# The y path of a chunked state-space layer: POOL's multiply moved behind the next xsd, D times x folded into a VectorE step, tanh of x in its own buffer

## The chip, the cores and the metric
One core of a Trainium2 chip runs the whole program. The metric is the time of one execution on the device in microseconds. Engines: TensorE (PE), VectorE (DVE), ScalarE (ACT), GpSimd (POOL), and SyncE (SP), which here only issues transfers.

## The reference, cut to what matters
Two blocks on 1024 tokens (2 sequences of 512), each followed by a residual and a layer norm: a state-space mixer (128 heads of 64, 8 groups, state 128) and a gated MLP with low-rank additions. The change is in the mixer:
```
gate, xBC, dt = split(hidden @ in_proj_w.T)
xBC = silu(conv4(xBC) + conv_b);   x, B, C = split(xBC)
dt  = softplus(dt + dt_bias);      xs = x * dt
Y_diag = einsum(Gm * L, xs)        # L: decays inside a chunk, Gm = C B^T
Y_off  = C, carried states, exp(A_cumsum)
y = (Y_diag + Y_off) + D * x
y = y * silu(gate)                 # then a norm over each group of 1024 channels
out = y @ out_proj_w.T
```
The kernel writes silu(v) as (1 + tanh(v/2)) * v/2, the halves being folded into the weights or into a later scale.

## The kernel before, in words
The 8192 inner channels are 64 tiles of 128 (two heads each), 8 tiles to a group. All 1024 tokens stand on the free axis, in 8 chunks of 128. A loop runs over the groups; in it a loop `j` runs over tiles 1 to 7 of the group, the last tile is written out behind the loop, and then come the group's output products, chunk by chunk (`out_chunk`). The loops exist once on each engine, and the order on an engine is the order of its code; semaphores connect them. Nothing is planned by a scheduler.

One tile, by what each engine does:
- TensorE: projects x into `px` and z into `pz` (24 products of 512 columns each: high and low parts), turns x (`turn`), multiplies the states (`states`, needs `xsd`), the diagonal part (`diag`, needs L times G and `xs`) into `pd`, and the carried part (`off`).
- VectorE: L times G in two steps (L1023), `xs` = x times dt (L1029), three taps of the convolution of the next x into `u` (L989), five steps of the recurrence over chunks (L1045 to L1056), silu of x (L1002), silu of z (L1011), `y_carried` into e2 (L1068) and `y_direct` (L1062), which adds `pd` to `yt`.
- ScalarE: first tap (L736), high part of the x weights (L725), `skip`, which writes D times x into `yt` (L791) once POOL has finished with the old one, the output weights (L795, L797), the exponential of e2 (L785, needs its load), tanh of x (L749), high part of the z weights (L730), tanh of z (L760), then the decays L of the next tile (16 ramps L769, the small ones L775 and L778, two exponentials L781).
- POOL: `xsd` (L293), low parts of the weights (L1374, L1379, L1384), the exponents (L1389, L1393), and `gated`: it adds e2 to `yt` (L1402), releases e2, and multiplies y, which holds silu of z, by `yt` (L1406).
- SP: per tile the two weight loads, Ab (the cumulated decays, broadcast over the partitions; waits for the small decays), the two halves of e2 (wait for `e2_free`), and the output weights (wait for L1384). The issues stand in this order in one queue.

In the names of rows, `e` is e2. tanh of x is written into `xT`, the buffer that the silu of x then overwrites and that TensorE turns; tanh of x therefore waits for the turn of the tile before.

## Time and profile before
| | before |
|---|---|
| median of 3 runs | 1940.11 us (1937.33 to 1944.26) |
| span of the profiled execution | 1940.0 us |
| PE busy | 1792.6 us (92%) |
| DVE busy | 1506.6 us (78%) |
| ACT busy | 1150.4 us (59%) |
| POOL busy | 786.9 us (41%) |
| chain that ended last, by engine | PE 38%, issue 22%, DVE 15%, ACT 10%, DMA 7%, POOL 6% |
| largest line of that chain | DMA e<-acum_scr 7% |

Shares are of the span. A matmul's record overlaps the next one's, so the busy time of PE is more than the time from start to start. "issue" is time in which an engine waited for nothing that the profile shows. A row of a timeline shows the start, the time from there to the end (of all instructions merged in it, where it ends in x2 or more), engine, line, operation and tiles, and in brackets how long the engine was idle ahead of it and for whom.

### The profile page before, as it was taken

What the parts mean: (1) busy time and instruction counts of PE and PEld (TensorE: products, weight loads), DVE (VectorE), ACT (ScalarE), POOL (GpSimd) and SP (SyncE); (2) the same over time, 40 slices, a digit from 0 to 9 for tenths busy, and PEclk for the clock granted to TensorE, in tenths of its full rate; (3) what the DMA queues carried; (4) which work ended last, traced back from release to release, by engine and by line L of the source; (5) the groups of instructions that cost most, each with busy time, mean ns of one, the idle gap of its engine ahead of it and who ended that gap; (6) DMA issues with size and microseconds to landing.
All of it is one profiled execution on the core that took longest, in us unless ns stands there. A gap on an engine that the chain in (4) does not pass through costs nothing.

```text
span 1940.0 us, 33260 instructions
## 1 busy us (share of the span) xinstructions
PE 1792.6 (92%) x10359; PEld 1486.4 (77%) x10359; DVE 1506.6 (78%) x1505; ACT 1150.4 (59%) x2125; POOL 786.9 (41%) x696
## 2 busy tenths in 40 slices
PE   5998999899998999899989999999989998699998
PEld 4777787778877787778777877778777877578877
DVE  7888868887887868886898688886888688884444
ACT  2687737773777547773878377654777377632221
POOL 1365215541555135531664155513553165333310
PEclk8999999999999999999999999999999999899999
DMA  4334214330434033411433043403342143302210
GB/s 143 120 122 122 66 44 132 111 114 5 133 100 143 19 91 107 137 65 43 130 113 114 5 134 112 132 16 92 115 128 65 44 136 108 96 11 72 77 32 38
DMA packets 68294, 173.98 MB, mean 90 GB/s; under 512 B 9168, under 2 KB 20720, under 8 KB 60080
## 3 DMA queue, kind: packets, MB, share of 16 engines
q1 hardware_dynamic: 68272, 173.69, 29.7%
q8 instruction: 13, 0.21, 0.0%
q14 instruction: 9, 0.07, 0.0%
HBM read 171.04 MB, written 2.62 MB: 90 GB/s over the span
## 4 chain that ended last, share of the span: by engine, by line
PE 38%; issue 22%; DVE 15%; ACT 10%; DMA 7%; POOL 6%; DVEq 1%; SPq 1%; ACTq 1%; POOLq 0%
DMA e<-acum_scr 7%; ACT L L769 4%; PE pd L538 4%; PE pd L540 4%; PE pd L539 4%; DVE u L989 3%; PE px L439 3%; PE px L441 3%; PE px L440 3%; POOL yt L1402 3%; PE pz L439 3%; PE pz L440 3%; PE pz L441 3%; PE pw L504 2%; DVE ysum L1097 2%
## 5 line engine op out<-in xcount | busy, mean ns | idle before, releaser
L1023 DVE TENSOR_TENSOR L<-L,G 128x1024 f32<-128x1024 f32 x128 | 272.3, 2166 | 117.9 <-ACT L L781 117.9
L769 ACT ACTIVATE L<-Ab,a_col 128x128 f32<-128x128 f32 x1024 | 306.4, 390 | 13.1 <-POOL a_col L1389 8.8
L989 DVE SCALAR_TENSOR_TENSOR u<-px,convx,u 128x1022 f32<-128x1022 f32 (+2 forms) x216 | 275.3, 1274 | 19.1 <-DVE u L989 9.9
L439 PE MATMUL pz<-hT_hi,wz_hi 128*128 128x512 f32 (+1 forms) x664 | 274.2, 413 | 0.9 <-DVE u L989 0.9
L439 PE MATMUL px<-hT_hi,wx_hi 128*128 128x512 f32 (+1 forms) x664 | 267.8, 403 | 0.9 <-DVE u L989 0.8
L441 PE MATMUL pz<-hT_hi,wz_lo 128*128 128x512 f32 (+1 forms) x664 | 261.4, 394 | 0.0
L441 PE MATMUL px<-hT_hi,wx_lo 128*128 128x512 f32 (+1 forms) x664 | 261.3, 393 | 0.0
L440 PE MATMUL pz<-hT_lo,wz_hi 128*128 128x512 f32 (+1 forms) x664 | 260.2, 392 | 0.0
L440 PE MATMUL px<-hT_lo,wx_hi 128*128 128x512 f32 (+1 forms) x664 | 259.9, 391 | 0.0
L1379 POOL TENSOR_TENSOR wz_lo<-wz_raw,wz_hi 128x512 fp32r<-128x512 f32 x73 | 116.2, 1592 | 258.4 <-ACT wz_hi L730 258.4
L538 PE MATMUL pd<-wo_hi,y_hi 128*128 128x512 f32 x512 | 204.5, 399 | 2.1 <-DVE y_lo L1085 2.1
L540 PE MATMUL pd<-wo_hi,y_lo 128*128 128x512 f32 x512 | 200.6, 392 | 0.0
L539 PE MATMUL pd<-wo_lo,y_hi 128*128 128x512 f32 x512 | 200.4, 391 | 0.0
L504 PE MATMUL pw<-xsd,B_tok 128*128 128x128 f32 x768 | 110.8, 298 | 92.8 <-POOL xsd L293 87.9
L293 POOL TENSOR_TENSOR xsd<-xs,w_st 128x384 f32<-128x384 f32 x126 | 101.8, 829 | 227.8 <-DVE xs L1029 227.8
L785 ACT ACTIVATE e<-e 128x1024 f32<-128x1024 f32 x64 | 67.7, 1057 | 209.0 <-DMA e<-acum_scr 209.0
L504 PEld LDWEIGHTS pw<-xsd,B_tok 128*128 128x128 f32 x768 | 99.0, 205 | 117.7 <-POOL xsd L293 112.0
L1458 POOL TENSOR_TENSOR rstd<-ms,halfneg 128x1 f32<-128x1 f32 x64 | 35.1, 549 | 329.2 <-DVE ms L1103 329.2
L1406 POOL TENSOR_TENSOR y<-y,yt 128x1024 f32 x56 | 148.9, 2660 | 15.9 <-POOL yt L1402 15.9
L441 PEld LDWEIGHTS pz<-hT_hi,wz_lo 128*128 128x128 f32 (+1 forms) x664 | 125.1, 188 | 29.1
L441 PEld LDWEIGHTS px<-hT_hi,wx_lo 128*128 128x128 f32 (+1 forms) x664 | 124.9, 188 | 28.9
L439 PEld LDWEIGHTS px<-hT_hi,wx_hi 128*128 128x128 f32 (+1 forms) x664 | 125.2, 189 | 25.1 <-issue 1.0
(167 smaller groups left out, 3798.6 us busy)
## 6 DMA issues: line engine op xcount, KB each, us to landing
Ab<-acum_scr SPq DMA_DIRECT2D x64, 1024.0 KB, 8.5
e<-acum_scr SPq DMA_DIRECT2D x128, 256.0 KB, 7.3
wx_raw<-in_wpair SPq DMA_DIRECT2D x73, 256.0 KB, 3.0
wz_raw<-in_wpair SPq DMA_DIRECT2D x73, 256.0 KB, 3.1
wo_raw<-in_wo SPq DMA_DIRECT2D x64, 256.0 KB, 2.6
wx_raw<-in_w1T SPq DMA_DIRECT2D x10, 256.0 KB, 2.9
wz_raw<-in_w3T SPq DMA_DIRECT2D x10, 256.0 KB, 2.9
wo_raw<-in_w2T SPq DMA_DIRECT2D x10, 256.0 KB, 2.9
```

What stands on the lines that cost most here:

```text
L439: e.matmul(ps[0:rows, b, :], w_hi[:, k, 0:rows], hT_hi[:, k, t], start=(k == 0), stop=False)
L440: e.matmul(ps[0:rows, b, :], w_hi[:, k, 0:rows], hT_lo[:, k, t], start=False, stop=False)
L441: mm = e.matmul(ps[0:rows, b, :], w_lo[:, k, 0:rows], hT_hi[:, k, t], start=False, stop=(k == KH - 1))
L504: mm = e.matmul(pw_st[:, b, c, :], B_tok[:, b, c, :], xsd[:, b, c, :], start=True, stop=True)
L538: e.matmul(po[:, r, :], y_hi[:, r, k, :], wo_hi[:, k, :], start=(k == 0), stop=False)
L539: e.matmul(po[:, r, :], y_hi[:, r, k, :], wo_lo[:, k, :], start=False, stop=False)
L540: mm = e.matmul(po[:, r, :], y_lo[:, r, k, :], wo_hi[:, k, :], start=False, stop=(k == TPG - 1))
L769: a = e.activation(L[:, h, c, :], Ab[:, h, c * P:(c + 1) * P], ACT.Relu, bias=a_col[:, c, h:h + 1], scale=-1.0)
L989: e.scalar_tensor_tensor(u3[:, :, back:LEN], ps[:, :, 0:LEN - back], w(TAPS - 1 - back), u3[:, :, back:LEN], ALU.mult, ALU.add).then_inc(s ...
L1023: e.tensor_tensor(L[:, h, :, :], L[:, h, :, :], G[:, :, :], ALU.mult).then_inc(gl_ok, 1)
L1379: e.tensor_tensor(wz_lo[:, :, :], wz_raw[:, :, :], wz_hi[:, :, :].bitcast(F32), ALU.subtract).then_inc(wz_lo_ok, 1)
L1406: e.tensor_tensor(y[:, ds(k, 1), :], y[:, ds(k, 1), :], yt[:, :].unsqueeze(1), ALU.mult).then_inc(y_ok, 1)
```

## The change
- ScalarE's `skip` is gone. `y_direct` on VectorE now computes xT times D plus `pd` into `yt` in one scalar-tensor-tensor step; it waits for `pe_diag` and for `y_ok` of the tile before.
- tanh of x is written to `thx`, which lies over the first half of `y_lo`; it no longer waits for the turn, and stands ahead of the exponential of e2 in the loop. The silu of x on VectorE reads `thx` and `u` and takes over the wait for the turn.
- VectorE's order in the loop is now recurrence, `y_direct`, silu of z, silu of x, `y_carried`.
- POOL's `gated` is split: `summed` adds e2 to `yt` and releases e2; then comes `xsd` of the next tile, and only then the multiply by y.

VectorE's loop body from the recurrence on, before (S is the state, e is e2, pd the diagonal product):
```order
L1056 TENSOR_TENSOR S<-S,pw 128x2x128
L1002 SCALAR_TENSOR_TENSOR xT<-xT,u 128x1024
...
L1011 SCALAR_TENSOR_TENSOR y<-y,pz 128x1024
L1068 TENSOR_TENSOR e<-e,pw 128x2x384
L1062 TENSOR_TENSOR yt<-yt,pd 128x1024
```
and after:
```order
L1053 TENSOR_TENSOR S<-S,pw 128x2x128
...
L1059 SCALAR_TENSOR_TENSOR yt<-xT,D_sb,pd 128x1024
...
L1008 SCALAR_TENSOR_TENSOR y<-y,pz 128x1024
L999 SCALAR_TENSOR_TENSOR xT<-thx,u 128x1024
L1066 TENSOR_TENSOR e<-e,pw 128x2x384
```
The direct part moved from last to first, the two silus changed places, and the carried part is now last.

POOL's loop body, before (it goes round from the last row to the first):
```order
L293 TENSOR_TENSOR xsd<-xs,w_st 128x384 x2
...
L1374 TENSOR_TENSOR wx_lo<-wx_raw,wx_hi 128x512
...
L1379 TENSOR_TENSOR wz_lo<-wz_raw,wz_hi 128x512
...
L1384 TENSOR_TENSOR wo_lo<-wo_raw,wo_hi 128x512
L1402 TENSOR_TENSOR yt<-yt,e 128x2x384
...
L1406 TENSOR_TENSOR y<-y,yt 128x1024
```
and after:
```order
L1372 TENSOR_TENSOR wx_lo<-wx_raw,wx_hi 128x512
...
L1377 TENSOR_TENSOR wz_lo<-wz_raw,wz_hi 128x512
...
L1382 TENSOR_TENSOR wo_lo<-wo_raw,wo_hi 128x512
L1400 TENSOR_TENSOR yt<-yt,e 128x2x384
L295 TENSOR_TENSOR xsd<-xs,w_st 128x384 x2
...
L1407 TENSOR_TENSOR y<-y,yt 128x1024
```
xsd of the next tile now stands between the two halves of `gated`.

The diff, cut to its core:
```diff
@@ -117,6 +117,9 @@
         e2 = sb("e2", [P, CH, P], stack=mix)
         y = sb("y", [P, TPG, TOK], stack=mix)
         y_hi = sb("y_hi", [P, 2, TPG, P], F32R, stack=mix)
+        early = ExitStack()
+        thx = sb("thx", [P, TOK], stack=early)
+        early.close()
         y_lo = sb("y_lo", [P, 2, TPG, P], F32R, stack=mix)
         wo_hi = sb("wo_hi", [P, TPG, HID], F32R, stack=mix)
         wo_lo = sb("wo_lo", [P, TPG, HID], F32R, stack=mix)
@@ -742,11 +744,12 @@
                 e.activation(u[:, :].rearrange("p (b t) -> p b t", b=BATCH), pz[:, :, :], ACT.Identity,
                              bias=convc[:, ds(g, 1), TAPS], scale=convc[:, ds(g, 1), TAPS - 1]).then_inc(tap0c, 1)
 
-            def tanh_x(m, n, n_g):
+            def tanh_x(m, q=None):
                 e.wait_ge(taps, done(3 * (m + 1)))
-                e.wait_ge(pe_t, done(n))
-                e.wait_ge(pe_g, done(n_g))
-                e.activation(xT[:, :], u[:, :], ACT.Tanh).then_inc(th_x, 1)
+                e.wait_ge(x_ok, done(m))
+                if q is not None:
+                    e.wait_ge(pe_out, done(q))
+                e.activation(thx[:, :], u[:, :], ACT.Tanh).then_inc(th_x, 1)
 
             def tanh_c(g):
                 e.wait_ge(tapsc, done(3 * (g + 1)))
@@ -783,12 +786,6 @@
             def decay_start(n):
                 e.wait_ge(s_e2, 16 * HPT * (n + 1))
                 e.activation(e2[:, :, :], e2[:, :, :], ACT.Exp).then_inc(e2_ok, 1)
-
-            def skip(n, m):
-
-                e.wait_ge(x_ok, done(m + 1))
-                e.wait_ge(y_ok, done(n))
-                e.activation(yt[:, :], xT[:, :], ACT.Copy, scale=D_sb[:, ds(n, 1)]).then_inc(y_skip, 1)
 
             def wo_split(n, k):
                 e.wait_ge(s_wo, 16 * (n + 1))
@@ -818,7 +815,7 @@
             def split_base():
                 e.wait_ge(m_par, 16)
                 e.wait_ge(pe_t, done(TILES))
-                e.wait_ge(y_skip, done(TILES))
+                e.wait_ge(y_diag, done(TILES))
                 e.activation(base[:, :], base_raw[:, :], ACT.Copy).then_inc(m_bhi, 1)
 
             def split_fac(i):
@@ -856,14 +853,14 @@
             split_z(1)
             e.wait_ge(par_ok, done(2))
             first_tap(0, 0)
-            tanh_x(0, 0, 0)
+            tanh_x(0)
             first_tap_c(0)
             tanh_c(0)
             first_tap(1, 1)
             split_x(2)
             split_z(2)
             tanh_z(1, 0, 0)
-            tanh_x(1, 0, 1)
+            tanh_x(1)
             decay_args(0)
             decay_exps(0)
 
@@ -873,10 +870,9 @@
                     m, n = m0 + 1 + j, n0 + j
                     first_tap(m, g + 1)
                     split_x(m + 1)
-                    skip(n - 1, m - 1)
                     wo_split(n - 1, j - 1)
+                    tanh_x(m)
                     decay_start(n - 1)
-                    tanh_x(m, n, g + 1)
                     split_z(m + 1)
                     tanh_z(m, j, g * CH)
                     decay_args(n)
@@ -886,11 +882,10 @@
                     first_tap(m, g + 1)
                 if not last:
                     split_x(m + 1)
-                skip(n - 1, m - 1)
                 wo_split(n - 1, TPG - 1)
                 decay_start(n - 1)
                 if not last:
-                    tanh_x(m, n, g + 1)
+                    tanh_x(m)
                     split_z(m + 1)
                 prepare_early(g * CH, n - 1)
                 if last:
@@ -918,7 +913,7 @@
                 if not last:
                     split_z(m + 2)
                     tanh_z(m + 1, 0, (g + 1) * CH)
-                    tanh_x(m + 1, n, g + 2)
+                    tanh_x(m + 1, (g + 1) * CH - 1)
 
             with e.Fori(0, GROUPS - 1) as g:
                 group(g, False)
@@ -997,9 +992,11 @@
                 e.wait_ge(tap0c, done(g + 1))
                 add_taps(pz, lambda i: convc[:, ds(g, 1), i], tapsc, 3 * g, which)
 
-            def silu_x(m):
+            def silu_x(m, n):
                 e.wait_ge(th_x, done(m + 1))
-                e.scalar_tensor_tensor(xT[:, :], xT[:, :], 1.0, u[:, :], ALU.add, ALU.mult).then_inc(x_ok, 1)
+                e.wait_ge(pe_t, done(n))
+                e.wait_ge(y_diag, done(n))
+                e.scalar_tensor_tensor(xT[:, :], thx[:, :], 1.0, u[:, :], ALU.add, ALU.mult).then_inc(x_ok, 1)
 
             def silu_c(g):
                 e.wait_ge(th_c, done(g + 1))
@@ -1058,8 +1055,9 @@
             def y_direct(n):
 
                 e.wait_ge(pe_diag, done(n + 1))
-                e.wait_ge(y_skip, done(n + 1))
-                e.tensor_tensor(yt[:, :], yt[:, :], pd[:, :, :].rearrange("p c n -> p (c n)"), ALU.add).then_inc(y_diag, 1)
+                e.wait_ge(y_ok, done(n))
+                e.scalar_tensor_tensor(yt[:, :], xT[:, :], D_sb[:, ds(n, 1)], pd[:, :, :].rearrange("p c n -> p (c n)"),
+                                       ALU.mult, ALU.add).then_inc(y_diag, 1)
 
             def y_carried(n):
                 e.wait_ge(pe_off, done(n + 1))
@@ -1156,7 +1154,7 @@
             taps_x(0, (2,))
             e.wait_ge(pe_cum, done(2))
             e.tensor_copy(a_tok[:, :, :], pw[:, :, :]).then_inc(dt_cp, 1)
-            silu_x(0)
+            silu_x(0, 0)
             taps_c(0)
             silu_c(0)
             take_b(0)
@@ -1217,17 +1215,17 @@
                 e.wait_ge(gl_ok, done(n0 * HPT))
                 e.tensor_tensor(G[:, :, :], pw[:, :, :], triu.unsqueeze(1).to_broadcast([P, CH, P]),
                                 ALU.mult).then_inc(g_ok, 1)
-                silu_x(m0 + 1)
+                silu_x(m0 + 1, n0)
                 with e.Fori(1, TPG) as j:
                     m, n = m0 + 1 + j, n0 + j - 1
                     times_g(n, g)
                     x_dt(n)
                     taps_x(m)
                     recur(n)
-                    silu_x(m)
+                    y_direct(n)
                     silu_z(n + 1, j)
+                    silu_x(m, n + 1)
                     y_carried(n)
-                    y_direct(n)
                 m, n = m0 + TPG + 1, n0 + TPG - 1
                 if last:
                     x_dt(n)
@@ -1245,7 +1243,7 @@
                     low_base()
                     low_fac(0)
                 if not last:
-                    silu_x(m)
+                    silu_x(m, n + 1)
                 y_carried(n)
                 gate_last(n)
                 if not last:
@@ -1393,7 +1391,7 @@
                 e.tensor_tensor(w_exp[:, :, :], Ab[:, :, P - 1::P].rearrange("p h c -> p c h"), a_col[:, :, :],
                                 ALU.subtract).then_inc(wexp_ok, 1)
 
-            def gated(n, k):
+            def summed(n):
 
                 e.wait_ge(y_diag, done(n + 1))
                 e.wait_ge(e2_off, done(n + 1))
@@ -1402,6 +1400,9 @@
                 e.tensor_tensor(yk, yk, ev, ALU.add).then_inc(y_add, 1)
                 e.wait_ge(y_add, done(n + 1))
                 e.sem_inc(e2_free, 1)
+
+            def gated(n, k):
+                e.wait_ge(y_add, done(n + 1))
                 e.wait_ge(z_ok, done(n + 1))
                 e.tensor_tensor(y[:, ds(k, 1), :], y[:, ds(k, 1), :], yt[:, :].unsqueeze(1), ALU.mult).then_inc(y_ok, 1)
 
@@ -1435,17 +1436,28 @@
             def group(g, last):
                 m0, n0 = g * (TPG + 1), g * TPG
                 low_z(m0 + 2)
-                with e.Fori(1, TPG) as j:
+                x_decayed(e, n0)
+
+                def tile(j, decayed=True):
                     m, n = m0 + 1 + j, n0 + j
-                    x_decayed(e, n - 1)
                     low_x(m + 1)
                     exponents(n)
                     low_z(m + 1)
                     low_o(n - 1, j - 1)
+                    summed(n - 1)
+                    if decayed:
+                        x_decayed(e, n)
                     gated(n - 1, j - 1)
+
+                if last:
+                    with e.Fori(1, TPG - 1) as j:
+                        tile(j)
+                    tile(TPG - 1, False)
+                else:
+                    with e.Fori(1, TPG) as j:
+                        tile(j)
                 m, n = m0 + TPG + 1, n0 + TPG
                 if not last:
-                    x_decayed(e, n - 1)
                     low_x(m + 1)
                     low_z(m + 1)
                     exponents(n)
```

## Rows read from the trace of the kernel before

**Rows 1.** Timeline of SP, the e2 loads: start us, length us, queue, line, tiles.
```profile
86.80 1.61 SPq L351 DMA_DIRECT2D e<-acum_scr  x2
...
199.97 0.52 SPq L351 DMA_DIRECT2D e<-acum_scr  x1
...
757.77 1.17 SPq L351 DMA_DIRECT2D e<-acum_scr  x2
...
1558.93 1.34 SPq L351 DMA_DIRECT2D e<-acum_scr  x2
...
1651.89 1.17 SPq L351 DMA_DIRECT2D e<-acum_scr  x2
...
1670.84 1.14 SPq L351 DMA_DIRECT2D e<-acum_scr  x2
```

**Rows 2.** Timeline of ScalarE: first and last e2 exponential counted, and one tile.
```profile
95.26 1.06 ACT L785 ACTIVATE e<-e 128x1024 f32<-128x1024 f32 x1 [2.66 <-DMA e<-acum_scr]
...
748.78 1.06 ACT L785 ACTIVATE e<-e 128x1024 f32<-128x1024 f32 x1 [4.54 <-DMA e<-acum_scr]
749.75 1.04 ACT L749 ACTIVATE xT<-u 128x1024 f32<-128x1024 f32 x1
750.70 0.61 ACT L730 ACTIVATE wz_hi<-wz_raw 128x512 fp32r<-128x512 f32 x1
751.22 1.00 ACT L760 ACTIVATE y<-pz 128x1024 f32 x1
752.12 4.79 ACT L769 ACTIVATE L<-Ab,a_col 128x128 f32<-128x128 f32 x16
...
766.99 1.06 ACT L785 ACTIVATE e<-e 128x1024 f32<-128x1024 f32 x1 [3.92 <-DMA e<-acum_scr]
...
1662.07 1.06 ACT L785 ACTIVATE e<-e 128x1024 f32<-128x1024 f32 x1 [4.91 <-DMA e<-acum_scr]
```

**Rows 3.** Timeline of VectorE: a group's first tile, one loop tile, one contended.
```profile
702.47 2.36 DVE L1023 TENSOR_TENSOR L<-L,G 128x1024 f32<-128x1024 f32 x2
...
752.37 1.22 DVE L1011 SCALAR_TENSOR_TENSOR y<-y,pz 128x1024 f32 x1 [0.32 <-ACT y L760]
753.51 0.95 DVE L1068 TENSOR_TENSOR e<-e,pw 128x768 f32<-128x768 f32 x1
...
758.12 3.18 DVE L1023 TENSOR_TENSOR L<-L,G 128x1024 f32<-128x1024 f32 x1 [2.53 <-ACT L L781]
762.35 1.21 DVE L1029 TENSOR_TENSOR xs<-pw,dt_tok 128x1024 f32<-128x1024 f32 x1
763.48 1.27 DVE L989 SCALAR_TENSOR_TENSOR u<-px,convx,u 128x1022 f32<-128x1022 f32 x1
...
769.42 1.22 DVE L1002 SCALAR_TENSOR_TENSOR xT<-xT,u 128x1024 f32<-128x1024 f32 x1
...
984.82 5.11 DVE L1023 TENSOR_TENSOR L<-L,G 128x1024 f32<-128x1024 f32 x2 [1.25 <-ACT L L781]
```

**Rows 4.** Timeline of POOL, the same loop tile.
```profile
753.16 1.30 POOL L1384 TENSOR_TENSOR wo_lo<-wo_raw,wo_hi 128x512 f32 x1
755.67 1.85 POOL L1402 TENSOR_TENSOR yt<-yt,e 128x768 f32<-128x768 f32 x1 [1.20 <-DVE yt L1062]
757.81 2.40 POOL L1406 TENSOR_TENSOR y<-y,yt 128x1024 f32 x1 [0.28 <-POOL yt L1402]
763.64 1.61 POOL L293 TENSOR_TENSOR xsd<-xs,w_st 128x384 f32<-128x384 f32 x2 [3.43 <-DVE xs L1029]
```

**Rows 5.** Timeline of TensorE: a group's end, and one loop tile.
```profile
650.07 0.38 PE L545 MATMUL pw<-const,ysum 128*128 128x2 f32 x2 [1.63 <-DVE ysum L1097]
...
752.09 0.48 PE L439 MATMUL px<-hT_hi,wx_hi 128*128 128x512 f32 x1
...
765.31 1.60 PE L504 MATMUL pw<-xsd,B_tok 128*128 128x128 f32 x12 [1.76 <-POOL xsd L293]
...
770.92 0.48 PE L439 MATMUL px<-hT_hi,wx_hi 128*128 128x512 f32 x1
```

More of the change, by code:

```diff
@@ L207, in build @@
         e2_ok = sem("e2_ready")
-        y_skip = sem("y_skip_written")
         yhi_ok = sem("y_hi_ready")
```

2 lines of the change are left out of this document (1 added, 1 removed).

## The prediction

> **What bounds the kernel now.** I read the table of engines and slices first (TensorE is 92% busy and no other engine over 78%, which looks like a TensorE-bound kernel), then the chain that ended last, whose largest entry inside a group is not a matmul but the load of e2 (`DMA e<-acum_scr`). So I took the timelines of one tile of the j loop, queue by queue.
>
> The loop's beat is the issue of the two e2 loads by SP [rows 1]. In each of the 8 groups I take the span from the second tile's issue to the eighth's, six intervals: 199.97 - 86.80 = 113.17 us in the first, 1670.84 - 1558.93 = 111.91 us in the last; the 8 spans sum to 907.0 us, or 18.90 us for each of 48 intervals. The other 1033 us (each group's first interval, its output products, the start, the MLP) are treated as fixed until the end of the sum.
>
> What fills 18.9 us? TensorE could go round in less: its x products start at 752.09 and again at 770.92, 18.83 us later, and 1.76 us of that is the wait ahead of the states for POOL's xsd [rows 5]. Its floor is about 17.0 us. The beat is set by a ring through four queues:
> 1. e2 issue to ScalarE's exponential of it, called D. From 757.77 to 766.99 it is 9.22 us; for the first of the 48 it is 95.26 - 86.80 = 8.46 us, for the last 1662.07 - 1651.89 = 10.18 us, over all 48 the mean is 9.32 us [rows 1, 2].
> 2. ScalarE from there, in its queue's order: exp of e2, tanh of x, split of z, tanh of z, 16 ramps of L (starts at 748.78, 749.75, 750.70, 751.22 and 752.12), the small decays [rows 2]; SP waits for the decays before it issues Ab and then e2. From the exponential at 748.78 to the next e2 issue at 757.77 is 8.99 us. So one interval is D + 8.99 = 18.3 us with a D of 9.3. I call this ring A.
>
> A second ring makes many intervals longer, and it is on VectorE. In the loop the two L times G products take from 758.12 to 762.35, 4.23 us; outside it, with POOL idle, the same two take 2.36 us [rows 3]. In the loop they start 0.31 us after POOL's y times yt (757.81, 2.40 us, so until 760.21), and 762.35 - 760.21 is 2.14 us, the uncontended length: VectorE stood still until POOL was done [rows 3, 4]. Where VectorE starts first, its pair costs even 5.11 us [rows 3], the row at 984.82, since POOL gets in between the two. From the exponential of e2 to L times G is 758.12 - 748.78 = 9.34 us; with 5.04 us for the pair, 1.13 us for xs (762.35 to 763.48), three taps (3 x 1.27 and about 0.3 us of waits between them, 4.1 us), the next tanh of x waits for the taps, and the exponential stands one ScalarE step of 0.97 us ahead of it: 9.34 + 5.04 + 1.13 + 4.1 - 0.97 + 0.1 = 18.7 us whatever D is [rows 2, 3].
>
> **The change part by part.** Times below count from an e2 issue as zero, with D = 9.3.
>
> *tanh of x into its own buffer.* It no longer has to wait for the turn of the old xT and goes ahead of the e2 exponential, into time in which ScalarE waits for the DMA (3.92 us of idle before the row at 766.99 [rows 2]). It needs the taps' end, which I place at 7.6 (below), so it ends at 8.6, ahead of 9.3. That takes 750.70 - 749.75 = 0.95 us out of ring A: D + 8.04. If the cover went (taps over 0.7 us later) the surplus would be paid in full.
>
> *D times x leaves ScalarE.* One 128x1024 pass there goes, some 1.1 us, but it stood before the DMA wait as well: worth nothing now. VectorE's add becomes a scalar-tensor-tensor with one operand in PSUM. Its nearest row is the silu of z, which is the same kind of step: 1.22 us [rows 3], as the taps of the same kind are 1.27. Bounds: 0 more than the add, at most a second pass, +1.2 us. I take 0. It moves ahead of the silus, directly behind the recurrence, where it waits for the diagonal product; that ends at about 9.6, and the step ends at 10.9, before tanh of z is there (12.1). So even +1.2 us would be covered.
>
> The Trainium skill, "Vector Engine (DVE) Microarchitecture Reference", "Points that are easy to get wrong", says that a scalar-tensor-tensor with two non-bf16 SBUF sources runs at half throughput. y_direct has one of its two in PSUM, so it would stay at 1.2 us; the silu of x has both in SBUF, and by the rule it would take some 2.4 us. The trace disagrees: it takes 1.22 us at 769.42 [rows 3], as long as the silu of z. By the rule ring B would be 1.2 us longer and nothing gained.
>
> *POOL's y times yt goes behind the next tile's xsd.* This is what frees VectorE. L times G then starts behind `summed` and finds POOL idle: 2.3 us instead of 4.2 to 5.0. Placed in time: the first half of L is ready 9.34 - 0.95 = 8.39 after the exponential, i.e. at D + 8.39 - 17.8 = -0.1 for the next issue's clock; L times G 0.1 to 2.4, xs to 3.5, taps to 7.6. `summed` ended 0.24 before the issue (755.67 + 1.85 = 757.52, issue 757.77 [rows 1, 4]), so the two miss each other by about 0.3 us. Bounds on that: 0, or 1.85 us of blocking if they meet. I take 0.
> POOL behind it: xsd 3.6 to 5.2 (1.61), y times yt to 7.7 (2.40), the split of x and the exponents to about 9.7, all before wz_hi is there (9.3 + 0.97 + 0.52 + 0.1 = 10.9). The moved multiply thus runs beside the taps, whose second operand is in PSUM, and costs nothing; it is done at 7.7 and y_direct, which now waits for it, starts at 9.7. TensorE gets xsd at 5.2 and has its z products behind it at about 4.4, so its wait shrinks from 1.8 to 0.8 us; nothing queued there is late.
>
> *The order silu z, silu x, y_carried.* This makes the ring that I expect to bind, B: exp of e2 0.97, split of z 0.52, tanh of z and the hop to VectorE (751.22 to 752.37) 1.15, silu z 1.14, then silu x. It has two operands in SBUF, and POOL's wo_lo (1.30, started 2.9 after the exponential, so until 4.2) is still running when silu x could start at 3.8: 0.4 us of blocking, read off the same way as above. Then silu x 1.14, y_carried 0.95 and the hop 0.1, `summed` 1.85, issue 0.24. Sum: 0.97 + 0.52 + 1.15 + 1.14 + 0.4 + 1.14 + 1.05 + 1.85 + 0.24 = 8.46 [rows 2 to 4]. Bounds on the blocking: 0 to 1.3 us. So an interval is D + 8.46, against D + 8.04 for A. ScalarE and VectorE together (exp of e2, L, L times G, xs, taps, tanh x) give 8.39 + 2.3 + 1.13 + 4.1 + 1.0 = 17.0 at least, as does TensorE.
>
> On the meeting of the two engines the Trainium skill, "SBUF — State Buffer", "Who interferes with whom", has a rule: one of the two engines holds the shared pair for a whole instruction, whichever was first, and a VectorE instruction with at most one SBUF input is never in it. The rows of 758.12 and 757.81 agree. By a bandwidth that the two share instead, the multiply would push the taps' end back by some 1.2 us (half of its 2.40), tanh of x would end 0.5 us behind D, and half of the gain would go.
>
> **Sum.** 9.32 + 8.46 = 17.8 us, against 18.90: 1.1 us in each of 48 intervals, 53 us. A few short Ds meet the 17.0 floor, which takes back some 3 us: 50 us. A group's first interval hangs on TensorE's turn and diagonal product, not on D, and the same steps follow them: 0. In the last tile of a group everything on TensorE comes 1.6 us earlier, but the first chunk's squares wait for a ScalarE chain that starts with the e2 exponential, and TensorE already waits 1.63 us there [rows 5], the row at 650.07: 0. Own time of the profiled execution 1940.0 - 50 = **1890 us**. Its span equals the median of the runs (1940.1), so no offset is applied.
>
> **Rivals.**
> *TensorE becomes the bound.* For: the floor of 17.0 is near. Against: it needs D below 8.5 on average. If silu x is never blocked and D falls because Ab is issued further ahead of e2: 48 x 1.9 = 91 us, 1849 us.
> *The e2 load eats the gain.* Four loads and e2 share the queues, and the same bytes come in a shorter time. For: D is 8.46 us in one row and 10.18 us in another for the same bytes [rows 1, 2]. If D grows by half of what is won: 48 x 0.5 = 24 us gained, 1916 us.
> *The half clock at the group's end.* TensorE's wait for the first squares grows from 1.6 to about 3.2 us. If the clock falls to 1.2 GHz behind it, each group repays up to 1.7 us: 1890 + 14 = 1904 us.
> *Slower: L times G stays slow.* If its length in the loop comes from something else than POOL's multiply (ScalarE writing L, the Ab load), the new order has tanh of x directly in front of the e2 exponential, in a ring that nothing relaxes: 8.39 + 4.23 + 1.13 + 4.1 + 1.0 = 18.9 us with the short form, 19.7 with 5.04. It decides from an average of 4.3 us on; midway, 19.3 - 18.9 = 0.4 us, 48 x 0.4 = 19 us: 1959 us. Against: the row at 702.47 and the arithmetic of 760.21.
> *Nothing changes.* The gain in the loop is paid back by meetings of `summed` and L times G (1.1 us each time): 1937 us.
>
> **How the numbers follow.** Forecast 0.50, TensorE bound 0.12, load eats half 0.15, half clock 0.10, slower 0.07, nothing 0.06. The 80% range leaves out the far ends of the first and of the slower rival: 1860 to 1922 us. About 0.3% (6 us) is what a measurement of this kernel can tell from no change. Faster by more: 0.87; within: 0.06; slower: 0.07.
>
> **What the changed profile would show.** L times G at 2.3 to 2.4 us for the pair and no POOL row beside it; the silu of x at up to 1.6 us; e2 issues 17.8 us apart, with ScalarE's idle before the exponential near 0.7 us since tanh x now stands in it; TensorE's wait before the states 0.8 us; taps still 1.27 us beside y times yt. It is wrong if the pair stays above 4 us, if y_direct waits for POOL instead of for the diagonal, or if D moves by more than 0.5 us.

## The result, and the profile after

The changed kernel takes 1853.37 us (median of 4 runs, 1843.0 to 1865.0); the kernel before, timed beside it, takes 1942.18 us (1937.33 to 1946.04). The ratio is 0.9543, with a 95% interval of 0.9496 to 0.959: 4.6% faster. The forecast was 1890 us in a range of 1860 to 1922, so the sign was right and the gain was under-estimated: 50 us were forecast and 85.4 came in the spans of the profiled executions (1940.0 before, 1854.6 after). The result lies below the range.

The page's table of engines, the chain that ended last (by engine, then by line), the group of L times G, and the e2 load's row among the DMA issues (times, KB, median us from issue to landing), all of the kernel after:
```profile
PE 1776.3 (96%) x10359; PEld 1481.9 (80%) x10359; DVE 1394.6 (75%) x1505; ACT 1076.6 (58%) x2061; POOL 737.6 (40%) x696
...
PE 60%; DVE 12%; issue 11%; DMA 5%; POOL 5%; ACT 5%; DVEq 1%; ACTq 0%; SPq 0%; POOLq 0%
PE px L441 5%; PE px L443 5%; PE px L442 5%; PE pz L441 5%; PE pz L443 5%; PE pz L442 5%; DMA e<-acum_scr 5%; PE pd L540 5%; PE pd L542 4%; PE pd L541 4%; PE pd L517 3%; PE pw L527 3%; DVE u L984 3%; PE pw L506 3%; POOL yt L1400 2%
...
L1020 DVE TENSOR_TENSOR L<-L,G 128x1024 f32<-128x1024 f32 x128 | 153.1, 1237 | 121.1 <-ACT L L784 121.1
...
e<-acum_scr SPq DMA_DIRECT2D x128, 256.0 KB, 6.6
```
TensorE's share of the chain went from 38% to 60%, "issue" from 22% to 11%, and the e2 load is no longer the largest line. The mean L times G went from 2166 to 1237 ns over 128 instructions; it was 272.3 us of VectorE and is 153.1. That row is the part of the mechanism that was foreseen. The last row is the part that was not: an e2 load's median landing time was 7.3 us before.

**The same tile.** Four timelines of the kernel after, for comparison with [rows 1 to 4]. SP:
```profile
742.14 1.17 SPq L353 DMA_DIRECT2D e<-acum_scr  x2
755.07 0.34 SPq L360 DMA_DIRECT2D wo_raw<-in_wo  x1
756.06 0.33 SPq L323 DMA_DIRECT2D wx_raw<-in_wpair  x1
756.64 0.33 SPq L327 DMA_DIRECT2D wz_raw<-in_wpair  x1
758.15 0.33 SPq L347 DMA_DIRECT2D Ab<-acum_scr  x1
759.03 1.17 SPq L353 DMA_DIRECT2D e<-acum_scr  x2
```
ScalarE:
```profile
749.71 1.06 ACT L752 ACTIVATE thx<-u 128x1024 f32<-128x1024 f32 x1 [3.66 <-DVE u L984]
750.67 1.04 ACT L788 ACTIVATE e<-e 128x1024 f32<-128x1024 f32 x1
```
VectorE:
```profile
742.14 2.36 DVE L1020 TENSOR_TENSOR L<-L,G 128x1024 f32<-128x1024 f32 x2 [2.25 <-ACT L L784]
744.41 1.22 DVE L1026 TENSOR_TENSOR xs<-pw,dt_tok 128x1024 f32<-128x1024 f32 x1
745.55 1.28 DVE L984 SCALAR_TENSOR_TENSOR u<-px,convx,u 128x1022 f32<-128x1022 f32 x1
746.98 2.69 DVE L984 SCALAR_TENSOR_TENSOR u<-px,convx,u 128x1020 f32<-128x1020 f32 x2 [0.16 <-DVE u L984]
...
751.88 1.28 DVE L1059 SCALAR_TENSOR_TENSOR yt<-xT,D_sb,pd 128x1024 f32<-128x1024 f32 x1 [0.23 <-PE pd L517]
753.29 1.22 DVE L1008 SCALAR_TENSOR_TENSOR y<-y,pz 128x1024 f32 x1
754.43 1.50 DVE L999 SCALAR_TENSOR_TENSOR xT<-thx,u 128x1024 f32<-128x1024 f32 x1
...
759.04 2.36 DVE L1020 TENSOR_TENSOR L<-L,G 128x1024 f32<-128x1024 f32 x2 [2.23 <-ACT L L784]
```
POOL:
```profile
745.71 1.62 POOL L295 TENSOR_TENSOR xsd<-xs,w_st 128x384 f32<-128x384 f32 x2 [3.80 <-DVE xs L1026]
747.29 2.38 POOL L1407 TENSOR_TENSOR y<-y,yt 128x1024 f32 x1
...
753.55 1.31 POOL L1382 TENSOR_TENSOR wo_lo<-wo_raw,wo_hi 128x512 f32 x1
756.95 1.85 POOL L1400 TENSOR_TENSOR yt<-yt,e 128x768 f32<-128x768 f32 x1 [2.09 <-DVE e L1066]
```
The e2 issues are 759.03 - 742.14 = 16.89 us apart. The multiply (747.29) stands beside the second and third tap and nothing of POOL stands beside L times G. The exponential of e2 has no wait on the DMA in this tile: tanh of x waited 3.66 us for the taps and the exponential follows it 8.53 us after its load's issue, by when the data are there. In [rows 2] the same instruction waited 4.54 us for the DMA.

**Where the time went.** Counted as the prediction does, six e2-issue intervals in each of 8 groups, the 48 intervals sum to 907.0 us before and 821.7 us after: 18.90 and 17.12 us each. Outside them it is 1940.0 - 907.0 = 1033.0 and 1854.6 - 821.7 = 1032.9 us. The whole gain is 48 x 1.78 us. In the 48 intervals D, from issue to exponential, averages 9.32 us before and 8.72 after, and ScalarE waited for the DMA in all 48 before and in 15 of 48 after. The load itself came earlier still: from the first issue to the landing of both halves it took 9.30 us before and 8.09 after, in the mean of the 48, and where it had landed first, tanh of x held the exponential. The waits of the kernel after, whole span (us, times, longest), in ScalarE's two lines and TensorE's:
```profile
ACT thx L752 <- DVE u L984: 214.6, 59, 16.7
...
ACT e L788 <- DMA e<-acum_scr: 40.8, 23, 5.5
...
PE pw L506 <- POOL xsd L295: 8.1, 13, 1.1
```
and of the kernel before:
```profile
ACT e L785 <- DMA e<-acum_scr: 209.0, 58, 6.0
...
PE pw L504 <- POOL xsd L293: 87.9, 56, 3.2
```
ScalarE's idle time did not go away: it changed its releaser from the DMA to VectorE's taps.

**What takes 16.9 us.** A ring through ScalarE and VectorE, read off the timelines above: exponential to L times G 759.04 - 750.67 = 8.37, L times G 744.41 - 742.14 = 2.27, xs 745.55 - 744.41 = 1.14, taps and their hand-overs 749.71 - 745.55 = 4.16, tanh of x 750.67 - 749.71 = 0.96; together 16.90. Both of its hand-overs have a wait (L times G 2.23 us for ScalarE, tanh of x 3.66 us for VectorE), which is how a ring looks when neither engine is full. TensorE's own round in that window, from the first x product at 736.34 to the next at 753.07, is 16.73 us:
```profile
736.34 0.48 PE L441 MATMUL px<-hT_hi,wx_hi 128*128 128x512 f32 x1
...
753.07 0.48 PE L441 MATMUL px<-hT_hi,wx_hi 128*128 128x512 f32 x1
```
So two limits stood within 0.2 us of each other. In six of the 8 groups the first of the six intervals is 16.67 to 16.68 us long, which is TensorE's length; the 33 intervals whose exponential did not wait for the load average 16.86, and the 15 others 17.69. Which of the limits holds, and why D fell, is what the runs had to tell.

### The profile page after: what moved, and what is told of

Its sections match the earlier page's. It is cut to its first block, busy times and chain, and to the rows that moved or that the text cites. A ratio compares the mean times of both kernels' runs of the same rounds, so it can differ in the third digit from the quotient of the medians.

```text
span 1854.6 us, 33250 instructions
## 1 busy us (share of the span) xinstructions
PE 1776.3 (96%) x10359; PEld 1481.9 (80%) x10359; DVE 1394.6 (75%) x1505; ACT 1076.6 (58%) x2061; POOL 737.6 (40%) x696
## 4 chain that ended last, share of the span: by engine, by line
PE 60%; DVE 12%; issue 11%; DMA 5%; POOL 5%; ACT 5%; DVEq 1%; ACTq 0%; SPq 0%; POOLq 0%
PE px L441 5%; PE px L443 5%; PE px L442 5%; PE pz L441 5%; PE pz L443 5%; PE pz L442 5%; DMA e<-acum_scr 5%; PE pd L540 5%; PE pd L542 4%; PE pd L541 4%; PE pd L517 3%; PE pw L527 3%; DVE u L984 3%; PE pw L506 3%; POOL yt L1400 2%
## 5 line engine op out<-in xcount | busy, mean ns | idle before, releaser
L984 DVE SCALAR_TENSOR_TENSOR u<-px,convx,u 128x1022 f32<-128x1022 f32 (+2 forms) x216 | 275.7, 1276 | 19.1 <-DVE u L984 9.9
L1020 DVE TENSOR_TENSOR L<-L,G 128x1024 f32<-128x1024 f32 x128 | 153.1, 1237 | 121.1 <-ACT L L784 121.1
L752 ACT ACTIVATE thx<-u 128x1024 f32<-128x1024 f32 x72 | 76.2, 1058 | 214.6 <-DVE u L984 214.6
L1377 POOL TENSOR_TENSOR wz_lo<-wz_raw,wz_hi 128x512 fp32r<-128x512 f32 x73 | 95.0, 1301 | 154.8 <-ACT wz_hi L732 154.8
L1400 POOL TENSOR_TENSOR yt<-yt,e 128x768 f32<-128x768 f32 x56 | 103.6, 1850 | 123.5 <-DVE e L1066 123.5
L442 PEld LDWEIGHTS px<-hT_lo,wx_hi 128*128 128x128 f32 (+1 forms) x664 | 125.1, 188 | 24.8
L441 PEld LDWEIGHTS pz<-hT_hi,wz_hi 128*128 128x128 f32 (+1 forms) x664 | 125.0, 188 | 22.7 <-DVE u L984 1.1
```

The costliest lines, as they stand in the source:

```text
L441: e.matmul(ps[0:rows, b, :], w_hi[:, k, 0:rows], hT_hi[:, k, t], start=(k == 0), stop=False)
L442: e.matmul(ps[0:rows, b, :], w_hi[:, k, 0:rows], hT_lo[:, k, t], start=False, stop=False)
L984: e.scalar_tensor_tensor(u3[:, :, back:LEN], ps[:, :, 0:LEN - back], w(TAPS - 1 - back), u3[:, :, back:LEN], ALU.mult, ALU.add).then_inc(s ...
L1020: e.tensor_tensor(L[:, h, :, :], L[:, h, :, :], G[:, :, :], ALU.mult).then_inc(gl_ok, 1)
L1377: e.tensor_tensor(wz_lo[:, :, :], wz_raw[:, :, :], wz_hi[:, :, :].bitcast(F32), ALU.subtract).then_inc(wz_lo_ok, 1)
L1400: e.tensor_tensor(yk, yk, ev, ALU.add).then_inc(y_add, 1)
```

## Experiments

Twelve kernels ran. Each ratio is to the kernel before on the same chip, with its 95% interval.

### Do the three parts need each other?

Kernel 1, the multiply put back in front of x_decayed, all else as changed:
```diff
                     summed(n - 1)
+                    gated(n - 1, j - 1)
                     if decayed:
                         x_decayed(e, n)
-                    gated(n - 1, j - 1)
```


> The changed kernel, but POOL multiplies y by yt directly behind the sum and computes xsd of the next tile after it, as before the change; everything else stays changed. Theory (the multiply meets L times G, and one engine waits for the other's whole instruction): the L times G pair goes back from 2.3 us to 4.2 or more, and since tanh of x now stands in front of the e2 exponential, the ring of ScalarE and VectorE is 16.9 + 1.9 to 2.7 = 18.8 to 19.6 us a tile: time 1935 to 1975 us. Rival (the gain is ScalarE's, from tanh and D times x leaving its path): the tile stays below 17.9 us and the time below 1895 us.

Measured: 1959.41 us, ratio 1.0099 (1.0077 to 1.0122). VectorE and POOL in its timeline:
```profile
761.16 4.88 DVE L1020 TENSOR_TENSOR L<-L,G 128x1024 f32<-128x1024 f32 x2 [1.56 <-ACT L L784]
```
```profile
761.96 3.00 POOL L1407 TENSOR_TENSOR y<-y,yt 128x1024 f32 x1 [0.34 <-POOL yt L1400]
```
The pair starts first, POOL comes in 0.8 us later, and both are long: 4.88 us where 2.36 is the length alone, 3.00 where 2.38 is. The loop's interval is 19.28 us and none of the 48 waits for the DMA. The mean L times G is 2228 ns. This is what was expected of a multiply that meets L times G.

Kernel 2, the kernel before with POOL's new order alone (`summed`, x_decayed, `gated`); the skip product stays on ScalarE:
```diff
+                    summed(n - 1)
+                    if decayed:
+                        x_decayed(e, n)
                     gated(n - 1, j - 1)
```


> The kernel before with only POOL's order changed: sum, xsd of the next tile, multiply. D times x stays on ScalarE, where it waits for that multiply (done about 7.5 us after the e2 issue), 1.15 us, then the output weights' two passes of 1.35 us, so the e2 exponential starts at 10.1 us instead of 9.3, and tanh of x follows it. Theory: L times G falls to 2.4 us, but the e2 exponential waits for ScalarE's own queue: tile 10.1 + 8.99 = 19.1 us, time 1940 to 1960 us, no gain: the two parts of the change need each other. Rival (L times G alone sets the loop): tile 17.3 us, time 1865 us.

Measured: 1985.69 us, 1.0237 (1.0214 to 1.0259); interval 19.36 us. L times G is fast here too (mean 1229 ns), yet the kernel is slower than before. ScalarE's timeline says why:
```profile
762.27 1.15 ACT L791 ACTIVATE yt<-xT,D_sb 128x1024 f32<-128x1024 f32 x1 [5.14 <-POOL y L1409]
```
D times x writes yt, which the moved multiply still reads. ScalarE waits 5.14 us for it, with the e2 exponential queued behind. The time is 26 us above the expected 1940 to 1960: the interval is 0.26 us longer than the 19.1 expected, and 21.5 us lie outside the 48 intervals (1983.9 - 929.4 = 1054.5 us, where it was 1033.0), which the expectation left alone.

Kernel 3, the changed kernel with D times x back on ScalarE:
```diff
                     split_x(m + 1)
+                    skip(n - 1, m - 1)
                     wo_split(n - 1, j - 1)
...
-                e.scalar_tensor_tensor(yt[:, :], xT[:, :], D_sb[:, ds(n, 1)], pd[:, :, :].rearrange("p c n -> p (c n)"),
-                                       ALU.mult, ALU.add).then_inc(y_diag, 1)
+                e.tensor_tensor(yt[:, :], yt[:, :], pd[:, :, :].rearrange("p c n -> p (c n)"), ALU.add).then_inc(y_diag, 1)
```


> The changed kernel, but D times x is ScalarE's again, ahead of the output weights, and waits for POOL's multiply, which now ends 7.5 us after the e2 issue. Theory: 7.6 + 1.05 (D times x) + 1.5 (output weights) + 0.95 (tanh) = 11.1 us until the e2 exponential instead of 8.5, so a tile of 11.1 + 8.36 = 19.5 us, time 1965 to 1975 us, slower than before the change. Rival (one pass of 1.1 us in ScalarE's idle time is free): 1853 us, or at most 1.1 us a tile, 1906 us.

Measured: 1985.09 us, 1.0237 (1.0203 to 1.027); interval 19.38 us. Its list of waits (us, times, longest):
```profile
ACT yt L795 <- POOL y L1415: 281.4, 56, 5.1
```
281.4 / 56 = 5.0 us in every tile. The interval is near the expected 19.5; the time is 10 us above the expected 1965 to 1975, with 1052.6 us outside the 48 intervals. The prediction priced "D times x leaves ScalarE" at nothing for what it removes; what it does is to make the multiply's new place possible.

Kernel 4, tanh of x in its own buffer and in its new place, and VectorE's new order; POOL's order and D times x undone:
```diff
+                    skip(n - 1, m - 1)
                     wo_split(n - 1, j - 1)
                     tanh_x(m)
                     decay_start(n - 1)
...
                     summed(n - 1)
+                    gated(n - 1, j - 1)
                     if decayed:
                         x_decayed(e, n)
-                    gated(n - 1, j - 1)
```


> The changed kernel with both other parts undone: POOL multiplies before xsd and D times x is on ScalarE; left are tanh in its own buffer ahead of the e2 exponential and VectorE's new order. Theory: L times G is blocked again (4.2 to 5.1 us), and the exponential now waits for tanh, tanh for the taps: 8.37 + 4.9 + 1.14 + 4.16 + 0.96 = 19.5 us a tile, some 1965 us: slower than before by 1%. Rival (tanh off the load's ring gives 0.95 us a tile by itself): 1895 us.

Measured: 1955.15 us, 1.0078 (1.0051 to 1.0104); interval 19.22 us, L times G 2196 ns. The expected 1965 was 10 us too high. With L times G slow, kernels 1 and 4 land on the slower rival of the prediction (1959 us): its arithmetic, 8.39 + 4.6 + 1.13 + 4.1 + 1.0 = 19.2 us with the pair at its median of 4.6 in both kernels, was sound, and only its premise was absent from the whole change.

Kernel 5, the changed kernel with tanh of x behind the e2 exponential:
```diff
-                    tanh_x(m)
                     decay_start(n - 1)
+                    tanh_x(m)
```


> The changed kernel, but in the loop tanh of x stands behind the e2 exponential again (still into its own buffer). Theory: the ring of ScalarE and VectorE loses its closing link, since the exponential no longer waits for the taps, but the ring through the e2 load gets 0.95 us longer, D + 9.3 us, and ScalarE waits for the DMA in nearly every tile; with the e2 issue 12.4 us of queue minus 3.96 us behind the output weights D is 8.5 to 8.9 us, so the tile is 17.9 us: 48 x 0.8 = 38 us more than the changed kernel, about 1892 us. Rival (the place of tanh did nothing; D alone fell): within 8 us of the changed kernel's 1853.

Measured: 1863.44 us, 0.9597 (0.9556 to 0.9638); interval 17.52 us, D 7.99 us, all 48 waiting for the DMA. This missed: 1892 was expected, with a D of 8.5 to 8.9 and an interval of 17.9. D came out at 8.0, and the placing costs 0.4 us a tile against the changed kernel. Over the 48 intervals that is 19 us; outside them this kernel is 9 us shorter (1023.8 us).

### Which limit holds the interval at 16.9 us?

Kernel 6, the changed kernel, TensorE relieved in each tile: z is projected without the hT_lo products.
```diff
-                    e.matmul(ps[0:rows, b, :], w_hi[:, k, 0:rows], hT_lo[:, k, t], start=False, stop=False)
+                    if low:
+                        e.matmul(ps[0:rows, b, :], w_hi[:, k, 0:rows], hT_lo[:, k, t], start=False, stop=False)
...
-                project(pz, wz_hi, wz_lo, steps=STEPS[:-1])
+                project(pz, wz_hi, wz_lo, steps=STEPS[:-1], low=False)
```


> The changed kernel, but z is projected without the products of hT_lo: 8 of 24 matmuls less a z tile, about 1.85 us of TensorE a loop tile. Theory TensorE bound: in the changed kernel the loop tile of 16.9 us is TensorE's own length, so with 15.1 us of work the next ring shows itself. That is D + 8.36 us (e2 load, then ScalarE, the silus, y_carried, summed), so with a D of 8.5 or less 16.9 again is possible only if D stays; if D falls to 7.5 the tile is 15.9 us. Rival, ring of ScalarE and VectorE (exp of e2, ramps and exps of L, L times G, xs, taps, tanh x: 8.37 + 2.27 + 1.14 + 4.16 + 0.96 = 16.9 us in rows of the changed kernel): the loop tile stays at 16.9 us and TensorE simply waits 1.8 us a tile; only the groups' tails get shorter, by about 2 us each, time about 1835 us.

Measured: 1833.65 us, 0.9443 (0.941 to 0.9477). The busy times of one interval (us; PE, PEld, DVE, ACT, POOL; clock, DMA share, GB/s):
```profile
677.25:694.15 16.90, 15.11 (x106) 12.53 (x105) 13.82 (x15) 13.10 (x29) 10.14 (x9) 1.00 0.43 140
```
TensorE is busy 15.11 of 16.90 us and now waits for xsd, 82.6 us in 56 tiles, 1.5 us each. The interval averages 17.16 us, the same as with all of the products (17.12). Removing TensorE work in the loop buys nothing there, so TensorE is not what holds most of the intervals; that the ScalarE-VectorE ring is, kernel 8 has to show. The 20 us that the run gained came outside the 48 intervals, 15 of them at the seven group ends, 74.2 us each against 76.3.

Kernel 7, the same edit on the kernel before:

> The kernel before with z projected without the products of hT_lo. Theory: before the change TensorE does not bind the loop, so the loop tile stays at 18.9 us and only the tails and the first intervals get shorter, by some 2 to 4 us a group: 1940 - 25 = 1915 us. Rival, TensorE binds before as well: 64 x 1.85 = 118 us less, 1822 us.

Measured: 1931.29 us, 0.9951 (0.9931 to 0.9972); interval 19.02 us (18.90 without the edit), TensorE waiting 159.4 us for xsd. The kernel before was not TensorE-bound in the loop, with 92% on its page. The time missed the expected 1915 us: 16.6 us were won outside the 48 intervals, and these became 5.9 us longer together. The mean granted clock fell from 0.985 to 0.959, with 102 us of the 48 intervals at 1.2 GHz where it was 22; how much of the miss is the clock's was not separated.

Kernel 8, the changed kernel with the ring shortened: the third tap covers 16 columns.
```diff
-                    e.scalar_tensor_tensor(u3[:, :, back:LEN], ps[:, :, 0:LEN - back], w(TAPS - 1 - back),
-                                           u3[:, :, back:LEN], ALU.mult, ALU.add).then_inc(step, 1)
+                    end = back + 16 if i == 2 else LEN
+                    e.scalar_tensor_tensor(u3[:, :, back:end], ps[:, :, 0:end - back], w(TAPS - 1 - back),
+                                           u3[:, :, back:end], ALU.mult, ALU.add).then_inc(step, 1)
```


> The changed kernel, but the third tap of each convolution covers 16 columns instead of 509 per sequence: some 1.1 us of VectorE less a tile. Theory TensorE bound: TensorE's 16.9 us stand, the loop tile does not change, TensorE's wait before the states stays near 0; time within 1% of the changed kernel. Rival, ring of ScalarE and VectorE: the loop tile falls by up to 1.1 us, to 15.8 us or to TensorE's floor if that is lower (16.7).

This kernel leaves out most of the third tap's sum. Measured: 1823.76 us, 0.9409 (0.9371 to 0.9447); interval 16.71 us, and 16.68 in the undisturbed tiles, where it was 16.86. So the ring did hold those. More than 1 us was cut from it and 0.2 us came of it in a steady tile; VectorE's y_direct now waits 42.3 us for TensorE's diagonal. The interval stopped at TensorE's round, 16.7 us. 12 of the 48 intervals still wait for the DMA.

Kernel 9, both edits:

> Both cuts together, z without hT_lo products and the short third tap. Whatever binds alone in the two others, here the ring through the e2 load is left: loop tile D + 8.36 us with ScalarE idle for the DMA ahead of every e2 exponential. If the load takes what is left of about 12.4 us from the issue of the output weights to the landing of e2 (the queue drains four loads of 2.3 MB at 190 GB/s), D is 8.4 us and the tile 16.8 us; if D is the load's own latency and free to fall, the tile goes below 16.3 us.

Measured: 1806.42 us, 0.9299 (0.9261 to 0.9338); interval 16.87 us with 27 of 48 waiting for the DMA again, D 8.20 us. With ring and TensorE both out of the way the e2 load comes back as the limit: the 27 intervals that wait are 17.39 us long, the 21 others 16.20, below the 16.9 of the ring and the 16.7 of TensorE. The mean is not below kernel 8's 16.71, although there is less work; why e2 lands later here (7.87 us against 6.64) was not followed up. Three limits lie within one microsecond.

### What sets D?

Kernel 10, the changed kernel with the output-weights load issued late, so that it stands nearer to the loads behind it:
```diff
+                if late:
+                    e.wait_ge(e2_off, done(n))
                 e.dma_start(wo_raw[:, :], wo_d[ds(n, 1), :, :].rearrange("a p n -> (a p) n")).then_inc(s_wo, 16)
```


> The changed kernel, but SP issues the load of the output weights, and with it the weight loads behind it in its queue, only after y_carried, some 1.9 us later than now; the e2 issue moves by less. Theory 1 (the e2 load ends when the queue has drained what was issued since the output weights, 12 to 12.7 us): with the gap from those weights to e2 down from 3.96 to 2.85 us, D goes up to 9.2 to 9.8 us, each e2 exponential waits for the DMA, and the tile is 18.5 us: time about 1920 us. Theory 2 (e2 takes its own time, whatever is in front): D stays below 8.7 us and the tile, set by the later issue, is 17.9 us: 1892 us.

Measured: 1968.83 us, 1.0156 (1.013 to 1.0182). SP's timeline, one tile, and ScalarE's exponential of it:
```profile
336.48 0.34 SPq L362 DMA_DIRECT2D wo_raw<-in_wo  x1
...
339.31 1.17 SPq L353 DMA_DIRECT2D e<-acum_scr  x2
```
```profile
349.62 1.06 ACT L790 ACTIVATE e<-e 128x1024 f32<-128x1024 f32 x1 [2.52 <-DMA e<-acum_scr]
```
The output-weights load stands 2.83 us ahead of e2, and D is 349.62 - 339.31 = 10.31 us. Over the loop D averages 9.77 us, 45 of 48 wait for the DMA, and the interval is 18.97 us. All of the change's instructions are in this kernel, L times G is fast (mean 1237 ns), and the whole gain is gone. Not all of that is D. Of the 1.85 us that the interval grew, D is 1.05. The other 0.8 is the edit's own: the two weight loads and Ab now stand between the late output weights and e2 in SP's order, and e2 is issued 1.06 us after `summed` has ended instead of 0.23. Another 23 us came outside the 48 intervals (1056.3 us, was 1032.9). So D was as expected (9.2 to 9.8) and the time was not: 1920 us was.

Kernel 11, the kernel before with fewer bytes ahead of e2: the output-weights load brings 16 of its 128 partitions.
```diff
-                e.dma_start(wo_raw[:, :], wo_d[ds(n, 1), :, :].rearrange("a p n -> (a p) n")).then_inc(s_wo, 16)
+                e.dma_start(wo_raw[0:16, :], wo_d[ds(n, 1), 0:16, :].rearrange("a p n -> (a p) n")).then_inc(s_wo, 16)
```


> The kernel before, but the load of the output weights carries 16 of 128 partitions (the other rows keep old values): 0.22 of 2.36 MB less per tile in the queue ahead of e2. Theory 1 (D is the rest of a queue that drains at 190 GB/s): D falls by 1.2 us from 9.3 to 8.1. The time falls by less, since the other ring of the kernel before (L times G blocked, 18.7 us whatever D is) then binds each tile: 1925 to 1935 us. Theory 2 (D is e2's own time): D stays at 9.3 us, time 1940 us.

Measured: 1928.01 us, 0.994 (0.992 to 0.996); interval 18.64 us, D 7.82 us (9.32 before). This kernel multiplies by output weights that are for the most part old. D fell by 1.5 us and the interval by 0.26, as expected: in the kernel before, the ring with the slow L times G stood right behind the load. Tanh of x waits 66.6 us for the taps here (28.6 before), and the mean L times G is 2298 ns.

Kernel 12, the changed kernel with e2 issued ahead of Ab:
```diff
-                    load_ab(g * TPG + k)
                     load_e2(g * TPG + k - 1)
+                    load_ab(g * TPG + k)
```


> The changed kernel, but SP issues e2 ahead of Ab in the loop. In the changed kernel 15 of 48 tiles still wait for the e2 load and are 17.3 to 18.3 us long, the others 16.7 to 16.9. Theory (e2 stands behind 1 MB of Ab in the queue): e2 lands 3 to 4 us earlier, no tile waits for it, Ab lands 1.5 us later, which ScalarE's ramps and POOL's exponents can bear or just not: loop tile 16.9 us, 8 to 12 us less than the changed kernel, about 1843 us. Rival (Ab is as tight as e2): w_exp and the ramps wait for Ab by about 1 us in many tiles, 17.5 us a tile, time 1875 us.

Measured: 1839.98 us, 0.9492 (0.9462 to 0.9522). One tile in SP's timeline, and its DMA issues:
```profile
758.80 0.33 SPq L360 DMA_DIRECT2D wo_raw<-in_wo  x1
...
762.77 1.16 SPq L353 DMA_DIRECT2D e<-acum_scr  x2
764.27 0.34 SPq L347 DMA_DIRECT2D Ab<-acum_scr  x1
```
```profile
Ab<-acum_scr SPq DMA_DIRECT2D x64, 1024.0 KB, 7.0
e<-acum_scr SPq DMA_DIRECT2D x128, 256.0 KB, 4.0
```
The same 256 KB land in 4.0 us where they took 6.6. Ab pays for it: from its own issue it takes about as long (7.0, was 7.4), but it is issued 2.5 us later, behind e2, and counted from the issue of the output weights it lands at 12.5 us where it landed at 10.6. Nothing in the loop needed it earlier: POOL waits 1.0 us in all for Ab. No exponential in the loop waits for the DMA, and the interval is 16.84 us in the mean; the time is what was expected (1843). It is the fastest kernel here that computes all of the reference: 13 us below the changed kernel's median, from another set of runs, and the two ratios' intervals still overlap a little (0.9496 against 0.9522).

## Why the prediction was wrong in size, point by point

**The step that failed: "Sum. 9.32 + 8.46 = 17.8 us".** Its second term held. In the 15 tiles that still wait for the load, the interval is 17.69 us with a D of 9.27, so 8.4 beside it, against 8.46. Its first term did not: D measured 8.72 us, 0.60 less, which also passes the 0.5 that the prediction named as a sign of being wrong. The prediction took D as a property of the load and carried the mean of before over; two of its sentences, the 0.12 for "TensorE becomes the bound" and the 3 us for "a few short Ds meet the 17.0 floor", rest on that. In the runs D is what is left of a burst of loads when e2 is issued, and the burst starts with the output weights. Means over the 48 intervals of a kernel, in us, with the landings as the trace times them: the gap from the output-weights issue to e2's, the time from there to the landing of e2's second half, and their sum, which is the length of the burst but for kernel 12, where Ab lands after it:

| kernel | gap | landing | sum |
|---|---|---|---|
| before | 3.38 | 9.30 | 12.68 |
| changed | 4.09 | 8.09 | 12.18 |
| 10, output weights late | 2.82 | 9.72 | 12.54 |
| 5, tanh of x behind the exponential | 4.26 | 7.96 | 12.22 |
| 8, short third tap | 4.83 | 6.64 | 11.47 |
| 11, 16 of 128 partitions | 3.70 | 7.79 | 11.49 |
| 12, e2 ahead of Ab | 4.10 | 4.79 | 8.89 |

The landing moves against the gap, from 9.72 to 6.64 us. The burst is not a constant, though. With the same 2.36 MB it is 12.68 us in one kernel and 11.47 in another, and single tiles of the changed kernel, all with a gap of 3.93 to 3.98 us, land after 6.3 to 9.9. What sets the rate in a single tile stays open. Fewer bytes shorten the burst: kernel 11 differs from the kernel before by one load, 0.23 MB of each burst, and has 1.2 us less. One such stretch of the kernel before, and one after (us, busy times, clock, DMA share, GB/s):
```profile
754.70:767.00 12.30, 10.54 (x57) 8.68 (x56) 9.48 (x7) 8.24 (x18) 7.39 (x7) 1.00 0.68 192
```
```profile
755.10:767.70 12.60, 12.60 (x83) 10.50 (x83) 10.04 (x12) 8.77 (x19) 6.94 (x5) 1.00 0.67 187
```
In this pair the rate is about the same, 190 GB/s, and so are the bytes (192 x 12.30 = 2.36 MB, 187 x 12.60 = 2.36 MB). In the mean the landing came 1.21 us earlier. 0.71 of it is the gap: e2 is issued 3.4 us behind the output weights before, 4.1 after. The other 0.50 is a shorter burst, 2.36 MB at 194 GB/s where it was 186, and no run says why. The rows say where the 0.7 us is from. The output weights go out when wo_lo is done (753.55 + 1.31 = 754.86, issue 755.07), e2 when `summed` is (756.95 + 1.85 = 758.80, issue 759.03); with y_direct and silu x now ahead of y_carried on VectorE, `summed` starts 756.95 - 754.86 = 2.09 us behind wo_lo's end, where it was 1.21 before [rows 4] (2.22 and 1.49 in the mean of the 48). So the order "silu z, silu x, y_carried", which the prediction booked as ring B's cost, paid some of itself back through a shorter D. That is read from the rows; no run undoes VectorE's order alone. The landing fell below the end of tanh of x (7.56 us in the 33 tiles that do not wait), the ring through the two engines became the limit there, and 17.12 us came out, not 17.8. Kernels 10 (D 9.8 over the loop), 11 (7.8) and 12 (4.0 us to landing) moved the load by one edit each, in the direction that this says.

The Trainium skill, "DMA: Bandwidth & Descriptors", "Queues, rings and completion order", says that on each DMA engine the descriptors of SP's queue are consumed in ring order. The trace agrees: with e2 ahead of Ab its landing fell from 6.6 to 4.0 us, and Ab's, counted from the start of the burst, rose from 10.6 to 12.5.

**The load rival.** It had the dependence and the wrong sign: "the same bytes come in a shorter time", so D would grow. Its own rows [rows 1, 2], 8.46 and 10.18 us for the same bytes, showed that D varies, and the question left unasked was with what. The output-weights issue, a few rows ahead in SP's timeline, was in no step. It answers for the means alone; the spread from tile to tile is as wide after the change as it was in those rows.

**The TensorE rival, 1849 us.** Close in time, and half right in cause. It had D falling "because Ab is issued further ahead of e2"; Ab stands 0.88 us ahead now (758.15, 759.03), 0.54 before. But what holds most of the intervals is the ScalarE-VectorE ring, by kernels 6 and 8 together, with TensorE 0.2 us behind it, by kernel 8. The prediction's own sum for that ring, 17.0 us, is within 0.1 us of the row. It was written down as a floor and never asked to carry a case.

**L times G: right.** The pair is 2.36 us, mean 2166 to 1237 ns, with no POOL row beside it. Kernels 1 and 4, where POOL's multiply stays, have 2228 and 2196 ns.

**The moved multiply beside the taps: right.** Two taps run beside POOL's 2.38 us from 747.29 and take 2.69 us together (746.98), and a tap is 1276 ns in the mean of 216, where it was 1274 before. The alternative in which the two share a bandwidth, and half of the gain is lost, is out.

**y_direct on VectorE: right.** 1.28 us (1281 ns in the mean of 64) where the add took 1213, and it waits for TensorE's diagonal, 17.4 us in all, as said. The removal of ScalarE's pass was valued at 0, since it stood ahead of a wait. That did not hurt the forecast of the whole change, but it is not what the pass is worth: with the multiply moved, keeping it on ScalarE makes the kernel 1985 us (kernel 3), which the text did not say.

**tanh of x ahead of the exponential: place right, use wrong.** It was to stand under the DMA wait and end at 8.6, ahead of D at 9.3. It ends at 8.53, as placed, but is now what the exponential follows. ScalarE's wait of "0.7 us" for the DMA was given for each tile; it is 40.8 us in 23 waits.

**silu x: right.** 1.50 us at 754.43, blocked at its start by wo_lo (753.55, 1.31); 0.28 us over the 1.22 that the step takes alone, for a predicted 0.4.

**TensorE's wait for the states: too large.** 0.8 us was predicted, 8.1 us in 13 waits came (87.9 us in 56 before). TensorE needs 16.7 us of an interval of 16.9, so it has little time left to wait.

**First intervals, group ends, clock: right.** 1033.0 and 1032.9 us outside the 48 intervals, and the half-clock rival did not come: the mean granted clock is 0.985 before and 0.988 after, with 39 and 44 us at 1.2 GHz outside the 48 intervals. Inside them it is 22 us before and 1 after, in a kernel before whose intervals TensorE did not hold (kernel 7).

**The range.** Its low end, 1860, was held by the 0.12 for D below 8.5. A term whose rows run from 8.46 to 10.18 and whose cause was not found should have kept its low end in the range: 48 x 1.9 = 91 us, 1849.

## What to carry to other kernels

A load's time from issue to use is no constant when several loads share a queue: count it from the first issue of the burst, with the bytes that are ahead of it, and ask how the change moves those issues against each other. Even so it is a mean with a spread of some microseconds, and belongs in the range as such. When a stage's limit is taken away, write down every ring that is within a microsecond as a case with its own chance, not as a floor; here three (the load 17.7, ScalarE with VectorE 16.9, TensorE 16.7 us) lay within a microsecond, and an engine at 96% was still not the first of them. And ask of each part of a change what the other parts need it for: parts priced at nothing by themselves (D times x leaving ScalarE) turned a gain of 85 us into a loss of 43 when left out.
